# Attention one-hots made in fp16 as node x edge and turned over by TensorE, counts in plain fp32

## What was changed

One-hots are now made first with the nodes on the partitions and the edges along the row, in fp16: DVE compares a row of edge numbers, the same on all 128 partitions, with the partition's own number (`part`). That is what `expand` wants as weights, so `hotT` needs no copy any more. PE then turns it over by an fp16 matmul with an fp16 identity, and ACT copies the result to `hot` in fp32 for `total`. The rows come from DRAM: `prepare` rounds `rel` to fp16 on ACT and SP stores it as `rel_d`; in the loop SP loads it in parts of four steps (2 KB, spread over all 128 partitions, so 256 KB written) into two buffers, 110 times. The counts take the weights as they are, in plain fp32 with 8 columns, so both instructions that made `parts` are gone, and the flush copies instead of adding two parts.

```diff
+    rel_d = nc.dram_tensor("rel_d", (TS, GE), F16).ap()
...
+                        for c in range(TCH):
+                            sp.wait_ge(rounded, c + 1)
+                            sp.dma_start(rel_d[c * P:(c + 1) * P, :], rel16[:, c, :]).then_inc(rel_out, 16)
+                        sp.wait_ge(rel_out, 16 * TCH)
...
+                        for c in range(TCH):
+                            act.wait_ge(masked, c + 1)
+                            nc.scalar.copy(rel16[:, c, :], rel[:, c, :]).then_inc(rounded, 1)
...
-                hot = sb(ctx, "hot1", [P, U, G, P], F32R)
-                hotT = sb(ctx, "hotT", [P, 2, G * P], F16)
+                hot = sb(ctx, "hot1", [P, U, G * P])
+                hotT = sb(ctx, "hotT", [P, U, G * P], F16)
+                rel16 = sb(ctx, "rel_rows", [P, 2, U // 2 * GE], F16)
+                ident16 = sb(ctx, "ident16b", [P, P], F16)
-                parts = sb(ctx, "parts", [P, 4, G, 2, HEADS], F32R)
...
+                    @block.sync
+                    def _(sp):
+                        part_of = U // 2 * GE
+                        rows = rel_d.rearrange("a b -> (a b)")
+                        for n in range(2 * ITERS):
+                            if n >= 2:
+                                sp.wait_ge(hot_made, (n - 1) * (U // 2))
+                            sp.dma_start(rel16[:, n % 2, :], rows[n * part_of:(n + 1) * part_of].partition_broadcast(P)).then_inc(rel_in[n % 2], 16)
...
+                        nc.scalar.copy(ident16[:, :], ident[:, :]).then_inc(ident_made, 1)
...
                             act.wait_ge(turned, s + 1)
-                            act.wait_ge(expanded, AHEAD + s - 1)
-                            nc.scalar.copy(hotT[:, u % 2, :], ps_h[:, 0:G * P]).then_inc(copied, 1)
+                            act.wait_ge(ps_made, s + 1)
+                            nc.scalar.copy(hot[:, u, :], ps_h[:, 0:G * P]).then_inc(copied, 1)
...
-                            act.wait_ge(ps_made, s + U - 3)
-                            nc.scalar.copy(parts[:, u % 4, :, 0, :], wgt[:, u, :].rearrange("p (g h) -> p g h", g=G)).then_inc(high, 1)
...
                             dve.wait_ge(ps_made, s + 1)
-                            nc.vector.tensor_tensor(hot[:, u, :, :], lane[:, :].unsqueeze(1).to_broadcast([P, G, P]),
-                                                    rel_t[:, ds(s * G, G)].unsqueeze(2).to_broadcast([P, G, P]),
+                            at = u % (U // 2) * GE
+                            dve.wait_ge(rel_in[u // (U // 2)], 16 * (i + 1))
+                            nc.vector.tensor_scalar(hotT[:, u, :], rel16[:, u // (U // 2), at:at + GE], part[:, 0:1], None,
                                                     ALU.is_equal).then_inc(hot_made, 1)
...
-                            dve.wait_ge(high, s + 1)
-                            nc.vector.tensor_tensor(parts[:, u % 4, :, 1, :], wgt[:, u, :].rearrange("p (g h) -> p g h", g=G),
-                                                    parts[:, u % 4, :, 0, :].bitcast(F32), ALU.subtract).then_inc(by_dve, 1)
...
-                            nc.vector.tensor_reduce(sums[:, ds(at + D, HEADS)], psc[:, 0:2 * HEADS].rearrange("p (t h) -> p h t", t=2),
-                                                    AX, ALU.add)
+                            nc.vector.tensor_copy(sums[:, ds(at + D, HEADS)], psc[:, 0:HEADS])
...
-                                last = nc.tensor.transpose(ps_h[:, g * P:(g + 1) * P], hot[:, u, g, :].bitcast(F32), ident[:, :])
+                                last = nc.tensor.matmul(ps_h[:, g * P:(g + 1) * P], hotT[:, u, g * P:(g + 1) * P], ident16[:, :], start=True, stop=True)
...
-                            pe.wait_ge(copied, s + 2)
+                            pe.wait_ge(hot_made, s + 1)
...
                             pe.wait_ge(by_act, s + 1)
                             pe.wait_ge(by_dve, s + 1)
+                            pe.wait_ge(copied, s + 2)
...
-                                last = nc.tensor.matmul(psc[:, 0:2 * HEADS], hot[:, u, g, :], parts[:, u % 4, g, :, :].rearrange("p t h -> p (t h)"),
+                                last = nc.tensor.matmul(psc[:, 0:HEADS], hot[:, u, g * P:(g + 1) * P], wgt[:, u, g * HEADS:(g + 1) * HEADS],
```

More of the change, by code:

```diff
@@ L85, in build @@
         ident = sb(life, "ident", [P, P])
+        part = sb(life, "part", [P, 1])
         ones = sb(life, "ones", [P, P])
@@ L112, in prepare @@
                 bound = sb(ctx, "bound", [P, 1])
-                part = sb(ctx, "part", [P, 1])
                 before = sb(ctx, "before", [P, GROUPS])
@@ L126, in prepare @@
                 rel = sb(ctx, "rel", [P, TCH, GE])
+                rel16 = sb(ctx, "rel16", [P, TCH, GE], F16)
                 inw = sb(ctx, "inw", [P, TCH, GE])
@@ L139, in prepare @@
                 rows_got, masked, turned, stored = sem("rows_got"), sem("masked"), sem("turned"), sem("stored")
-                chain = sem("chain")
+                chain, rounded, rel_out = sem("chain"), sem("rel_rounded"), sem("rel_out")
                 @nc_block()
@@ L156, in _ @@
                                          fill[:, k, :]).then_inc(padded, 16)
+                        for c in range(TCH):
+                            sp.wait_ge(rounded, c + 1)
+                            sp.dma_start(rel_d[c * P:(c + 1) * P, :], rel16[:, c, :]).then_inc(rel_out, 16)
+                        sp.wait_ge(rel_out, 16 * TCH)
+                    @block.scalar
+                    def _(act):
+                        for c in range(TCH):
+                            act.wait_ge(masked, c + 1)
+                            nc.scalar.copy(rel16[:, c, :], rel[:, c, :]).then_inc(rounded, 1)
                     @block.gpsimd
@@ L1044, in attend @@
                     sem("reduced"), sem("clipped"), sem("weighed"), sem("scaled_by_act"), sem("scaled_by_dve"))
-                ps_made, high = sem("ps_made1"), sem("weights_high")
+                ps_made, rel_in, ident_made = sem("ps_made1"), sems("rel_in", 2), sem("ident_made")
                 slots = sums[:, :].bitcast(F16)
@@ L1139, in scale @@
                             w = wgt[:, u, :].rearrange("p (g h) -> p g h", g=G)[:, :, HA:HEADS]
-                            nc.vector.tensor_tensor(v, v, w.unsqueeze(3).to_broadcast([P, G, HEADS - HA, DH]), ALU.mult)
-                            dve.wait_ge(high, s + 1)
-                            nc.vector.tensor_tensor(parts[:, u % 4, :, 1, :], wgt[:, u, :].rearrange("p (g h) -> p g h", g=G),
-                                                    parts[:, u % 4, :, 0, :].bitcast(F32), ALU.subtract).then_inc(by_dve, 1)
+                            nc.vector.tensor_tensor(v, v, w.unsqueeze(3).to_broadcast([P, G, HEADS - HA, DH]), ALU.mult).then_inc(by_dve, 1)
                         def reduce(s, i, u):
@@ L1194, in _ @@
                         pe.sem_inc(expanded, AHEAD)
+                        pe.wait_ge(ident_made, 1)
                         def turn(s, i, u):
@@ L1208, in expand @@
                                 for k in range(2):
-                                    last = nc.tensor.matmul(ps_q[u % 2][:, g * D:(g + 1) * D], hotT[:, u % 2, g * P:(g + 1) * P],
+                                    last = nc.tensor.matmul(ps_q[u % 2][:, g * D:(g + 1) * D], hotT[:, u, g * P:(g + 1) * P],
                                                             slots[:, ds(col * 2 + k * D, D)], start=(k == 0), stop=(k == 1))
@@ L1219, in total @@
                                 pe.wait_ge(clipped, s + 2)
-                                nc.tensor.matmul(psc[:, 0:2 * HEADS], zero[0:1, 0:P], zero[0:1, 0:2 * HEADS],
+                                nc.tensor.matmul(psc[:, 0:HEADS], zero[0:1, 0:P], zero[0:1, 0:HEADS],
                                                  start=True, stop=False, skip_group_check=True)
@@ L1223, in total @@
                             pe.wait_ge(by_dve, s + 1)
+                            pe.wait_ge(copied, s + 2)
                             for g in range(G):
-                                nc.tensor.matmul(pss[:, ds(par, D)], hot[:, u, g, :].bitcast(F32), kv[:, u, g, D:2 * D],
+                                nc.tensor.matmul(pss[:, ds(par, D)], hot[:, u, g * P:(g + 1) * P], kv[:, u, g, D:2 * D],
                                                  start=False, stop=(g == G - 1), skip_group_check=True)
                             for g in range(G):
-                                last = nc.tensor.matmul(psc[:, 0:2 * HEADS], hot[:, u, g, :], parts[:, u % 4, g, :, :].rearrange("p t h -> p (t h)"),
+                                last = nc.tensor.matmul(psc[:, 0:HEADS], hot[:, u, g * P:(g + 1) * P], wgt[:, u, g * HEADS:(g + 1) * HEADS],
                                                         start=False, stop=(g == G - 1), skip_group_check=True)
```

## The computation

```python
Q, K, V = (x @ W).reshape(N, 8, 64)            # for Wq, Wk, Wv
score = einsum('ehd,ehd->eh', K[src], Q[dst]) / 8
score = exp(clip(score, -5, 5))[..., None]      # one weight per edge and head
wV = segment_sum(V[src] * score, dst)           # per target node
Z = segment_sum(score, dst)
h_attn = wV / (Z + 1e-6)
```

## The kernel as it stood

| what | value |
|---|---|
| median of 3 runs | 3674.06 us |
| the profiled execution, its own time | 3672.54 us |
| its span, first to last instruction | 3670.7 us |
| PE, DVE, ACT, POOL busy over the span | 81%, 68%, 44%, 54% |
| mean granted TensorE clock | 0.876 |

### One profiled run, no edit

The page is one execution under the profiler, slowest core; times in us unless marked ns, Lnnn a source line. Parts: engine busy times, 40 slices in busy tenths (PEclk is TensorE's granted clock), DMA queues, the critical chain, the costliest instruction groups (busy, mean ns, idle before and its releaser), DMA issues. The chain is left out here.

```text
span 3670.7 us, 59649 instructions
## 1 busy us (share of the span) xinstructions
PE 2972.1 (81%) x11648; PEld 1502.1 (41%) x11649; DVE 2502.4 (68%) x4615; ACT 1632.5 (44%) x6216; POOL 1993.1 (54%) x1929
## 2 busy tenths in 40 slices
PE   4877676767666775999989999999999999999640
PEld 2432222222222221788864444444444444444210
DVE  4653333333333334555549999999999999999999
ACT  2530000000000001222238999999999999999410
POOL 1017777777777773111116555555555555555456
PEclk9997767777777666999999999999999999999865
DMA  2446666666666663344438888888888888888337
GB/s 79 148 140 174 176 175 175 175 177 180 177 175 175 176 177 118 132 150 150 144 139 301 274 279 274 278 276 276 278 274 276 275 275 277 276 275 276 91 118 216
DMA packets 263476, 750.48 MB, mean 204 GB/s; under 512 B 54179, under 2 KB 54181, under 8 KB 263402
## 3 DMA queue, kind: packets, MB, share of 16 engines
q0 software_dynamic: 197504, 615.66, 52.9%
q1 hardware_dynamic: 58910, 121.60, 10.2%
q10 hardware_dynamic: 7020, 12.80, 0.9%
HBM read 750.45 MB, written 77.83 MB: 226 GB/s over the span
## 5 line engine op out<-in xcount | busy, mean ns | idle before, releaser
L1082 POOL DMA_INDIRECT kv<-kv_d,src_t x880 | 878.5, 998 | 631.2 <-PE psw L1228 460.7
L833 POOL DMA_INDIRECT rows<-y_d,src_t x880 | 894.4, 1016 | 492.9 <-issue 262.2
L1104 ACT ACTIVATE kv<-kv,wgt 128x64 f32<-128x64 f32 x4400 | 1096.9, 334 | 0.0
L1225 PE MATMUL psa<-kv,hot 128*128 128x512 f32 x1760 | 863.1, 613 | 29.3 <-ACT kv L1104 27.9
L923 PE MATMUL pss<-rows,hot 128*128 128x512 f16 x1760 | 624.4, 488 | 296.2 <-DMA rows<-y_d,src_t 243.9
L1134 DVE TENSOR_TENSOR kv<-kv,ps_q 128x1024 f32<-128x1024 f32 x440 | 534.5, 1215 | 31.2 <-PE ps_q L1209 22.6
L1147 DVE TENSOR_REDUCE score<-kv 128x16 f32<-128x1024 f32 x440 | 532.9, 1211 | 0.0
L1021 ACT ACTIVATE var<-var 128x512 f32<-128x512 f32 x2 | 1.3, 629 | 1184.9 <-DVE var L1008 1184.9
L1225 PEld LDWEIGHTS psa<-kv,hot 128*128 128x128 f32 x1760 | 303.4, 189 | 396.3 <-issue 387.3
L1209 PE MATMUL ps_q<-sums,hotT 128*128 x1760 | 453.4, 380 | 0.1
L857 DVE TENSOR_SCALAR rd<-psc 128x1 f32 (+1 forms) x49 | 7.8, 158 | 596.2 <-PE psc L925 596.2
(11 more groups left out here) (191 smaller groups left out, 3569.3 us busy)
## 6 DMA issues: line engine op xcount, KB each, us to landing
kv_d<-o_sb SPq DMA_DIRECT2D x49, 512.0 KB, 2.8
rows<-y_d,src_t POOLq DMA_INDIRECT x880, 3.7
kv<-kv_d,src_t POOLq DMA_INDIRECT x880, 5.3
y_d<-y SPq DMA_DIRECT2D x49, 256.0 KB, 2.0
x_d<-x_sb SPq DMA_DIRECT2D x49, 256.0 KB, 3.3
h_d<-h SPq DMA_DIRECT2D x49, 256.0 KB, 3.4
h1b<-h_d SPq DMA_DIRECT2D x49, 256.0 KB, 2.7
x1b<-x_d SPq DMA_DIRECT2D x49, 256.0 KB, 3.9
```

Of the source, the lines that this page charges most:

```text
L833: pool.indirect_dma_start(rows[:, u, g, :], None, y_d[0:N, :], bass.IndirectOffsetOnAxis(src_t[:, m:m + 1], 0), bounds_check=limit, oob_is ...
L1082: pool.indirect_dma_start(kv[:, u, g, :], None, kv_d[0:N, :], bass.IndirectOffsetOnAxis(src_t[:, m:m + 1], 0), bounds_check=limit, oob_is_ ...
L1104: last = nc.scalar.mul(v, v, wgt[:, u, g * HEADS + h:g * HEADS + h + 1])
L1225: nc.tensor.matmul(pss[:, ds(par, D)], hot[:, u, g, :].bitcast(F32), kv[:, u, g, D:2 * D], start=False, stop=(g == G - 1), skip_group_chec ...
```

## On the chip

The edit saved 0.93% of the run time.

The change makes the kernel faster: 3639.84 us (3638.73 to 3642.8, 4 runs) against 3674.46 us (4 runs), a ratio of 0.9907 [0.989, 0.9924], or 35 us. The forecast was 3620, 54 us, in a range of 3594 to 3660. The profiled execution has a span of 3638.0 us, 32.7 less than before.

What follows compares the result with a forecast made beforehand. DVE and the chain were taken to bound at 3.22 us a step; afterwards the chain, 9.37 over three, taken as 3.11. Saving 48 us plus 6 at turns, 54, gave 3618.5 profiled, 3620 median; range 3594 to 3660.

Steps and rivals of the forecast that it cites:

- the chain: DVE multiply, clip, ACT exponential, scaling, PE total, expand, back to multiply three steps later: 9.67 us, forecast 9.37.
- The low part's 0.09: On DVE, the instruction making the low part of the weights goes, saving 0.09 us a step.
- The one-hot: On DVE, the fp16 comparison would be 0.23 us long, 0.19 less than now; bounds: gain 0 to 0.25.
- DVE is hardly held up by POOL: Claimed from the small clip's median of 167 ns while POOL wrote descriptors for 58% of the loop; no cost taken.
- The prediction's last sign of being wrong: Steps staying at 3.2 though DVE has gaps, meaning a link of the chain was priced too low.
- the third rival: DVE and POOL shut each other out: one-hot waits 0.29 on average, DVE's step 3.23, no gain, 3674 us; 7%.
- the copy: ACT's copy out of PSUM, now writing fp32, twice the bytes: costs nothing more; bound 0.35 over again.
- Three loads: PE's count weight loads that show, 0.11 us apart: 0.33 a step, the first hidden under the big matmuls.
- The extra wait: PE's added wait in total for ACT's copy, made four positions earlier: 0 to 0.1 us, taken as 0.05.
- DMA: Row loads hidden, landing 2.7 us against 12.4 allowed; they add 0.23 a step, DMA engines need 2.99.
- Prepare: The added ACT copy and store of rel end at about 41.8, before DVE's last copy: hidden, else about 1 us.
- Windows and loop turns: Windows cost the same as now; DVE's slack hides most of the 0.20 late issue at loop turns, 6 us.

Runs made afterwards that it cites:

- e8: Kernel before, with the sums by node (total and flush) one position later, taking a step out of the three-step loop of dependences: 3689.3 us, ratio 1.0041.
- e4: Kernel after with the counts as before (F32R, 16 columns, high and low part), so only the one-hots changed: 3639.2 us, ratio 0.9903.
- e3: Kernel before with only the counts changed to plain fp32, 8 columns, no high and low part: 3674.1 us, ratio 0.9997.
- e2: Kernel after with the sums by node (total on PE, flush on DVE) one position later: 3611.6 us, ratio 0.9829.
- e6: Kernel after with the one-hot comparing with constant 0.0 instead of each partition's own number, leaving out selection by node: 3640.3 us, ratio 0.9908.
- e11: Kernel after with the sums by node one position later and the clip in a form with two fp32 inputs: 3609.8 us, ratio 0.9825.
- e12: Kernel after with sums one position later, PE's flush wait moved behind the big matmuls, and the clip with two inputs: 3587.4 us, ratio 0.9768.
- e5: Kernel after with POOL's gathers of a step made to wait for DVE's clip of six steps earlier, clip untouched: 3629.7 us, ratio 0.9879.
- e1: Kernel after with the clip as an instruction with two fp32 inputs, its upper limit from a tile of fives: 3631.9 us, ratio 0.9885.
- e9: Kernel after with PE, at a new window, waiting for the flush only after the four big matmuls, ahead of the counts: 3628.7 us, ratio 0.9878.

## Looking back

### Why the prediction was right, and where its sum was off

- **DVE and the chain both bound the kernel at 3.22.** Right: relieving the chain alone (e8) left plain steps at 3.23, and with DVE's own step down to 3.08 (e4) the chain still held them at 3.16. (e3 relieved DVE by 0.09 and gave nothing, but PE's own step had grown to 3.19 there.) After the change the chain decides with PE close behind, as forecast: taking the chain away (e2) left steps of 3.05, PE's.
- **DVE.** The low part's 0.09 went. The one-hot was mis-sized: 0.28 long, not 0.23, and 0.19 of DVE (2594.83 to 2595.02) where there were 0.33, so -0.14 and not -0.19. e6 shows why: the scalar for each partition costs 0.06. The one-hot itself varied with POOL in 4 of the 440 steps only (0.40 to 0.51). DVE's floor is then 3.22 - 0.09 - 0.14 = 2.99, not 2.94; the free steps of e11 and e12 behind a loop turn are 3.01. The first 45 us of the kernel before had a hint that I passed over, an instruction with such a scalar above the one I took (though it also reads integers):

```profile
L245 DVE TENSOR_SCALAR rel<-eidx,win_col 128x256 f32<-128x256 int32 x4 | 1.4, 350 | 13.0 <-DMA eidx<-dst_pad,grp_col 13.0
```

- **"DVE is hardly held up by POOL": this step failed.** It rested on the clip's median of 167, which was a matter of where the gathers happened to end. With a shorter step they end on the clip: +0.17 in the chain, and with the one-hot's +0.06 and -0.12 from the terms that came out smaller, 9.53 where the terms gave 9.42. Moving the gathers (e5) or changing the clip's form (e1) takes the 0.16 out again in the typical three steps (9.37 and 9.36). The prediction's last sign of being wrong came true in the steady stretch: 3.18 a step, though DVE has gaps, and the link priced too low is that from the clip to the exponential. It is the third rival's mechanism, on another instruction and at a smaller price: 0.16 in three steps and not 0.29 in each, so it took a part of the gain and not all. The Trainium skill (page "SBUF — State Buffer", section "Who interferes with whom") says that a Vector instruction in one of its 2-port fast modes and a GpSimd instruction shut each other out for the whole instruction. The trace agrees that a clip can be held to a gather's end (2595.35 against 2595.38), and not on the length: a clip that begins early under a gather is 0.17 long (last section). In which mode the clip ran, no row shows.
- **ACT.** -0.12 against -0.11, and the copy took 0.35 with fp32 written, as with fp16.
- **PE.** Three loads show in 0.41, (0.41 - 0.19) / 2 = 0.11 apart, as forecast. From `total`'s first matmul to `expand` it is 2.29 where it was 2.23, +0.06 against +0.09; turn to turn behind a backlog 2603.50 - 2600.44 = 3.06 against 3.08. The extra wait cost 0 and not 0.05.
- **DMA.** Hidden, as forecast, though a landing took 6.4 and not 2.7. The DMA engines' time in a step rose from 0.81 x 3.39 = 2.75 to 0.87 x 3.30 = 2.87: 0.12 and not 0.23.
- **Prepare.** Hidden: the last of ACT's copies ended at 39.2, and DVE's last copy stood where it had been:

```profile
38.81 0.41 ACT L168 CAST rel<-rel 128x256 f16<-128x256 f32 x1 [1.44 <-DVE idf L263]
...
42.37 0.85 DVE L267 CAST src_t<-ps_t 128x256 int32<-128x256 f32 x2 [0.36 <-PE ps_t L214]
```

- **Windows and loop turns.** Forecast 0 and -6. Measured by the table: plain steps -0.094 x 440 = -41 (forecast -48), turns 0.30 above a plain step before and after, so 0, and windows 0.17 dearer, +8. Sum -33, the trace's own difference. About 2 of the 8 are a single window: PE stood idle 1.18 for its flush, the granted clock fell to 0.50 (1.2 GHz) from 2197.8 to 2201.2, and the step took 5.54 where others took 3.70. Why the other windows are dearer was not tested by itself; e9 takes 0.32 off by moving PE's wait. The turn's 0.20 of late issue was to be hidden by DVE's slack, and was not. In e12, where PE binds plain steps, the multiply behind a turn still starts 0.33 late by issue (median), and the next steps take 3.01, DVE's own, against PE's 3.05: there is only 0.04 a step to make it good. What makes the issue late stays open.

- **The sum.** With its terms added up rightly, 9.42 / 3 = 3.14 in place of 3.12, the forecast's own way would have given 3.13 for a step, -40 in plain steps, and 3628. That the measured plain steps meet this (3.13, -41) is luck, two things that cancel: the steady three take 9.53, 3.18 a step, but behind a window or a turn the steps run for a while at PE's 3.05, which the forecast left out. Of the 21 us between forecast and result (in the trace, 54 and 33), 7 are so the slip, 6 the turns and 8 the windows. The 21 us therefore do not show the price of the step that failed; e1 and e5 do, 8 to 10 us, which lie in the plain steps.

### What to carry to other kernels

When two bounds lie level, work out both after the change and ask what else moves with the new period: an instruction that was never disturbed can fall into another engine's shadow, and then what is saved ahead of it is given back in it. A median length proves at most that an instruction is mostly undisturbed at this phase, not at another (e5's median clip is short, and 183 of 440 are held); look at the longest ones and what stood beside them. And once PE binds, a wait that used to hide (here that for the flush) is worth moving behind work that does not need it.

### What the runs showed of the hardware

A gather's instruction on POOL held small DVE instructions only near its end. In the kernel after, by start and end of each in the trace, 237 of the 440 clips began 0.3 to 0.5 us before a gather's end: they were 0.32 to 0.43 long and ended 0.02 to 0.03 before it did. The 111 that began 0.5 to 1.0 before an end, under the same 0.99 us instruction, were 0.16 to 0.18. With the gathers moved (e5), the 133 clips that began 0.2 to 0.3 before an end were 0.26 to 0.33 long, and the 104 that began less than 0.15 before it 0.16 to 0.17. The clip of e1, with two inputs, was held only where it began 0.1 to 0.3 before the end, and was free at 0.3 to 0.5, where 188 of them fell. What the two engines share the runs do not show, only the timing.

A scalar for each partition, instead of a constant, made a 128x256 fp16 comparison 278 instead of 216 ns long (e6).

An idle stretch of PE could cost more than itself: in e8, 1.43 of idle stood ahead of a granted clock of 0.50 for 3.4 us, in which four big matmuls took 3.54 instead of 1.98. It did so in 7 of 48 windows and not in the others.
